# Layer-norm roots and scaling moved from VectorE to GpSimd and ScalarE, and the Gram setup moved into the sort

### What does this kernel compute?

```python
def _layernorm(x, axis=-1, eps=1e-05):
    m = jnp.mean(x, axis=axis, keepdims=True)
    v = jnp.var(x, axis=axis, keepdims=True)
    return (x - m) / jnp.sqrt(v + eps)
...
# _L0_gnn_ref
neighbor_sum = jnp.einsum('bnm,bmd->bnd', adjacency, x)
agg = epsilon * x + neighbor_sum
h = jnp.einsum('bnd,dh->bnh', agg, W1) + b1
h = jax.nn.silu(_rmsnorm(h, rms_weight))
out = jnp.einsum('bnh,hd->bnd', h, W2) + b2
...
x = x + _L0_gnn_ref(_layernorm(x, axis=-1), adj, ...)
x = x + _L0_ffn_ref(_layernorm(x, axis=-1), ...)   # edge softmax over 524288 edges gates four experts
```

### What does the change do?

1. The Gram matrix of W1 and two sums with b1, which the RMS norm needs, are made while VectorE sorts: ScalarE copies the transposed W1 ahead of its counts, and VectorE takes the result in the middle of its key sort. Before, ScalarE copied W1 after its first 16 counts.
2. In steps -1 to 13 VectorE leaves the roots and both normalisations to GpSimd: one power of -0.5 on 128x6, then a subtract-and-multiply for each of the four half tiles.
3. From step 14 on VectorE takes the roots by Newton again and makes -mean*root, and ScalarE applies both normalisations.
4. ScalarE, not VectorE, copies the table rows out of PSUM. TensorE computes the root rows and the RMS sums before the second FFN matmul (it did so after it), and VectorE adds that matmul's result after the bias-and-scale. In step 14 the window positions are made at the step's beginning, not its end. The split of the experts' bias moves from the setup to step 35.

```diff
+        BIAS_STEP = GRAPHS + 3
+        POOLED = COUNT_STEPS
...
+            def normalise(i, p):
+                q = 1 - p
+                pool.wait_ge(s["ms_ready"], i + 3)
+                some(pool, s["rb_in_psum"], i - 2)
+                some(pool, s["xn_ready"], i + 1)
+                some(pool, s["x2n_ready"], i - 4)
+                nc.gpsimd.tensor_tensor(root[:, :], var[:, :], nhalf[:, :], ALU.pow).then_inc(s["root_ready"], 1)
+                pool.wait_ge(s["root_ready"], i + 2)
+                if on(i, 4):
+                    some(pool, s["x2nT_in_psum"], i - 5)
+                    for u in range(2):
+                        last = nc.gpsimd.tensor_scalar(x2n[:, p, u, :], xs[:, 2 * (i - 4) + u, :], mvs[:, q, 1, u, 0:1], root[:, 2 + u:3 + u],
+                                                       ALU.subtract, ALU.mult)
+                    last.then_inc(s["x2n_ready"], 1)
+                some(pool, s["aggT_in_psum"], i)
+                for u in range(2):
+                    last = nc.gpsimd.tensor_scalar(xn[:, q, u, :], xs[:, 2 * (i + 1) + u, :], mvs[:, q, 0, u, 0:1], root[:, u:u + 1],
+                                                   ALU.subtract, ALU.mult)
+                last.then_inc(s["xn_ready"], 1)
+            for i in range(FIRST + 1, POOLED):
+                normalise(i, i % 2)
@@ TensorE, step: window matmuls early; root rows and ss ahead of the second FFN matmul
+                if isinstance(i, int) and i == COUNT_STEPS:
+                    pe.wait_ge(s["above_counted"], P)
+                    pe.wait_ge(s["x1_ready"], i - 3)
+                    pe.wait_ge(s["tb_ready"], i - 4)
+                    nc.tensor.matmul(windows_bank, above[:, :], ident[:, :], start=True, stop=False)
+                    nc.tensor.matmul(windows_bank, ones[0:1, :], list_base[:, :], start=False, stop=True).then_inc(s["above_in_psum"], 1)
...
+                if on(i, 2):
+                    pe.wait_ge(s["root_ready"], i + 2)
+                    some(pe, s["x2nT_ready"], i - 4)
+                    some(pe, s["rb_ready"], i - 2)
+                    for u in range(2):
+                        last = nc.tensor.matmul(ps_R[:, u * P:(u + 1) * P], root[:, 4 + u:5 + u].to_broadcast([P, P]),
+                                                ident[:, :], start=True, stop=True)
+                    last.then_inc(s["rb_in_psum"], 1)
+                if on(i, 1):
+                    pe.wait_ge(s["form_ready"], i)
+                    some(pe, s["ms_ready"], i + 3, None)
+                    some(pe, s["aggT_ready"], i + 1)
+                    for u in range(2):
+                        last = nc.tensor.matmul(ps_Q[:, u:u + 1], form[:, q, u * P:(u + 1) * P], ones[:, 0:1], start=True, stop=True)
+                    last.then_inc(s["ss_in_psum"], 1)
@@ ScalarE, before the counts, and in a step
+            act.wait_ge(s["weights"], 16 * 16)
+            act.wait_ge(s["pool_const"], 2)
+            act.wait_ge(s["w1T_in_psum"], 1)
+            nc.scalar.activation(w1T, bank_T[:, :].rearrange("p (c d) -> p c d", c=HC), ACT.Identity).then_inc(s["w1T_ready"], 1)
...
+                if i == COUNT_STEPS:
+                    act.wait_ge(s["sent_ready"], 1)
+                    act.wait_ge(s["list_pad"], 1)
+                    act.dma_start(lists.rearrange("(p c) one -> p (c one)", p=P), sent.bitcast(i32)).then_inc(s["lists_stored"], 16)
+                if on(i, 5):
+                    act.wait_ge(s["tb_in_psum"], i - 4)
+                    some(act, tb_stored[q], 16 * half(i - 5, q), None)
+                    nc.scalar.activation(tb[:, q, :, :].rearrange("p u c -> p (u c)"), ps_B, ACT.Identity).then_inc(s["tb_ready"], 1)
+                if i == COUNT_STEPS:
+                    act.wait_ge(s["above_in_psum"], 1)
+                    nc.scalar.activation(window_at[:, :], windows_bank, ACT.Identity, scale=0.5).then_inc(s["windows_ready"], 1)
...
+                if on(i, 4) and i >= POOLED:
+                    act.wait_ge(s["centre_ready"], i - POOLED + 1)
+                    some(act, s["x2nT_in_psum"], i - 5)
+                    for u in range(2):
+                        last = nc.scalar.activation(x2n[:, p, u, :], xs[:, 2 * (i - 4) + u, :], ACT.Identity,
+                                                    bias=centre[:, 1, u:u + 1], scale=root[:, 2 + u:3 + u])
+                    last.then_inc(s["x2n_ready"], 1)
...
+                if on(i, -1) and i >= POOLED:
+                    act.wait_ge(s["centre_ready"], i - POOLED + 1)
+                    some(act, s["aggT_in_psum"], i)
+                    for u in range(2):
+                        last = nc.scalar.activation(xn[:, q, u, :], xs[:, 2 * (i + 1) + u, :], ACT.Identity,
+                                                    bias=centre[:, 0, u:u + 1], scale=root[:, u:u + 1])
+                    last.then_inc(s["xn_ready"], 1)
@@ VectorE, the sort before the pipeline
+            take_keys(0, REAL1, range(0, ECOLS // SEG // 2))
+            dve.wait_ge(s["weights"], 16 * 16)
+            dve.wait_ge(s["pool_const"], 2)
+            dve.wait_ge(s["gram_in_psum"], 1)
+            V.tensor_copy(gram[:, :], bank_A[:, 0:D])
+            V.tensor_scalar(cross[:, 0:1], bank_A[:, D:D + 1], 2.0, None, ALU.mult)
+            V.tensor_scalar(cross[:, 1:2], bank_A[:, D + 1:D + 2], H * RMS_EPS, None, ALU.add).then_inc(s["gram_ready"], 1)
+            take_keys(0, REAL1, range(ECOLS // SEG // 2, ECOLS // SEG))
@@ VectorE, step
+                if on(i, -1) or on(i, 4):
+                    last = V.tensor_scalar(var[:, 0:4].rearrange("p (k u) -> p k u", k=2), mvs[:, q, :, :, 1], LN_EPS, None, ALU.add)
+                if on(i, 2):
+                    dve.wait_ge(s["ss_in_psum"], i - 1)
...
-                if on(i, 5):
-                    def table_out():
-                        dve.wait_ge(s["tb_in_psum"], i - 4)
-                        some(dve, tb_stored[q], 16 * half(i - 5, q), None)
-                        V.tensor_copy(tb[:, q, :, :], ps_B.rearrange("p (u c) -> p u c", u=2)).then_inc(s["tb_ready"], 1)
...
+                if FIRST < i < POOLED:
+                    last.then_inc(s["ms_ready"], 1)
+                    for filler in fillers:
+                        filler()
+                elif on(i, -1) or on(i, 2) or on(i, 4):
                     link("ms_ready", i + 3, last)
-                    if peeled:
-                        some(dve, s["rb_in_psum"], i - 2)
-                    rsqrt("newton", var[:, :], root[:, :], nhalf[:, :], newt[:, :], i + 1, fillers).then_inc(s["root_ready"], 1)
+                    some(dve, s["rb_in_psum"], i - 2)
+                    some(dve, s["xn_ready"], i + 1)
+                    some(dve, s["x2n_ready"], i - 4)
+                    rsqrt("newton", var[:, :], root[:, :], nhalf[:, :], newt[:, :], i - POOLED, fillers).then_inc(s["root_ready"], 1)
                     dve.wait_ge(s["root_ready"], i + 2)
+                    V.scalar_tensor_tensor(centre[:, :, :], mvs[:, q, :, :, 0], -1.0, root[:, 0:4].rearrange("p (k u) -> p k u", k=2),
+                                           ALU.mult, ALU.mult).then_inc(s["centre_ready"], 1)
                 else:
                     V.tensor_copy(newt[:, 0:1], var[:, 0:1]).then_inc(s["ms_ready"], 1)
                     for filler in fillers:
                         filler()
-                if on(i, 4):
-                    if peeled:
-                        some(dve, s["x2nT_in_psum"], i - 5)
-                    for u in range(2):
-                        last = V.tensor_scalar(x2n[:, p, u, :], tiles(i - 4)[u], mv2[:, p, u, 0:1], root[:, 4 + u:5 + u], ALU.subtract, ALU.mult)
-                    last.then_inc(s["x2n_ready"], 1)
-                if on(i, -1):
-                    if peeled:
-                        some(dve, s["aggT_in_psum"], i)
-                    for u in range(2):
-                        last = V.tensor_scalar(xn[:, q, u, :], tiles(i + 1)[u], mv[:, q, u, 0:1], root[:, u:u + 1], ALU.subtract, ALU.mult)
-                    last.then_inc(s["xn_ready"], 1)
...
-                if on(i, 3):
-                    xg = xs[:, bass.ds(2 * (i - 3), 2), :]
-                    dve.wait_ge(s["o_in_psum"], i - 2)
-                    V.tensor_tensor(xg, xg, ps_O, ALU.add).then_inc(s["x1_ready"], 1)
...
+                    xg = xs[:, bass.ds(2 * (i - 3), 2), :]
+                    dve.wait_ge(s["o_in_psum"], i - 2)
+                    V.tensor_tensor(xg, xg, ps_O, ALU.add).then_inc(s["x1_ready"], 1)
...
+                if i == BIAS_STEP:
+                    stack(be2_r, be2_parts).then_inc(s["be2_ready"], 1)
```

More of the change, by code:

```diff
@@ L232, in build @@
         st = sb("st", [P, 2, 6])
-        mv = sb("mv", [P, 2, 2, 2])
+        mvs = sb("mvs", [P, 2, 2, 2, 2])
+        centre = sb("centre", [P, 2, 2])
         var = sb("var", [P, 6])
@@ L238, in build @@
         st2 = sb("st2", [P, 2, 6])
-        mv2 = sb("mv2", [P, 2, 2, 2])
         idx = sb("idx", [P, 2], i32)
```

(84 more changed lines are left out.)

### What did one profiled run look like?

The page is one execution under the profiler, slowest core; times in us unless marked ns, Lnnn a source line. Parts: engine busy times, 40 slices in busy tenths (PEclk is TensorE's granted clock), DMA queues, the critical chain, the costliest instruction groups (busy, mean ns, idle before and its releaser), DMA issues. The chain is left out here.

```text
span 1115.6 us, 15948 instructions
## 1 busy us (share of the span) xinstructions
PE 765.8 (69%) x4636; PEld 628.1 (56%) x4636; DVE 897.1 (80%) x3029; ACT 419.0 (38%) x1036; POOL 580.8 (52%) x529
## 2 busy tenths in 40 slices
PE   0002688888989977996999999999997212434323
PEld 0002467777777766875888888888885202121123
DVE  7994999996888886999699970388887788989388
ACT  1004677773333333553555555200000312425223
POOL 2000000004777764047777777788888878787400
PEclk9999988898999996997999999855555565665656
DMA  7000101112222212111222220000000111435401
GB/s 247 0 0 14 43 26 41 38 45 53 54 51 56 56 8 12 58 62 48 79 73 70 81 84 9 9 7 7 7 7 8 9 46 38 121 91 152 110 19 38
DMA packets 72794, 55.14 MB, mean 49 GB/s; under 512 B 32534, under 2 KB 65433, under 8 KB 72732
## 3 DMA queue, kind: packets, MB, share of 16 engines
q1 hardware_dynamic: 56204, 48.72, 13.8%
q0 software_dynamic: 16384, 5.54, 6.1%
q10 hardware_dynamic: 144, 0.20, 0.0%
HBM read 36.65 MB, written 17.76 MB: 49 GB/s over the span
## 5 line engine op out<-in xcount | busy, mean ns | idle before, releaser
L563 POOL DMA_INDIRECT sb_arena<-table,sb_arena x384 | 445.9, 1161 | 168.5 <-issue 116.7
L547 POOL DMA_INDIRECT sb_late<-lists,sb_window_at x128 | 127.9, 999 | 298.2 <-DMA lists<-sb_arena 256.5
L743 PE MATMUL ps_four<-sb_late 128*128 128x64 bf16 x1064 | 138.0, 301 | 3.1 <-DVE sb_late L1396 0.3
L1394 DVE TENSOR_TENSOR sb_late<-sb_far_lo,sb_iota_lo 128x1792 bf16<-128x1792 bf16 x76 | 83.1, 1093 | 69.0 <-PE ps_four L743 66.2
L743 PEld LDWEIGHTS ps_four<-sb_late 128*128 128x128 bf16 x1064 | 122.4, 143 | 18.5 <-DVE sb_late L1396 16.9
L716 PE MATMUL ps_four<-sb_we,sb_arena 128*128 128x128 f32 x1024 | 131.9, 282 | 0.0
L716 PEld LDWEIGHTS ps_four<-sb_we,sb_arena 128*128 128x128 f32 x1024 | 119.7, 192 | 14.7 <-issue 14.7
L708 PE MATMUL ps_H<-sb_x2nT,sb_we 128*128 (+1 forms) x512 | 124.6, 388 | 0.0
L931 ACT ACTIVATE sb_arena<-ps_H,sb_be_c 128x256 f32<-128x256 f32 x256 | 107.2, 471 | 30.5 <-PE ps_H L708 28.6
L708 PEld LDWEIGHTS ps_H<-sb_x2nT,sb_we 128*128 128x128 f32 x512 | 95.1, 196 | 11.0
L859 ACT ACTIVATE sb_arena<-sb_arena,sb_owner_mid 128x368 f32<-128x368 f32 x128 | 76.6, 598 | 52.7 <-DVE sb_arena L1124 49.8
(11 more groups left out here) (279 smaller groups left out, 1406.1 us busy)
## 6 DMA issues: line engine op xcount, KB each, us to landing
outputs<-sb_arena SPq DMA_DIRECT2D x24, 512.0 KB, 2.6
sb_arena<-outputs SPq DMA_DIRECT2D x12, 1024.0 KB, 6.2
sb_arena<-in_adj SPq DMA_DIRECT2D x32, 256.0 KB
sb_arena<-table,sb_arena POOLq DMA_INDIRECT x384, 2.8
sb_x2nT<-in_L_ffn_edge_index SPq DMA_DIRECT2D x8, 512.0 KB, 7.7
sb_xs<-in_x SPq DMA_DIRECT2D x32, 128.0 KB, 2.6
out_x<-sb_xs SPq DMA_DIRECT2D x12, 256.0 KB, 2.6
sb_late<-lists,sb_window_at POOLq DMA_INDIRECT x128
```

The lines of the kernel that those rows point to most:

```text
L547: pool.indirect_dma_start(bk.bitcast(i32)[:, p * WINDOW:(p + 1) * WINDOW], None, lists, bass.IndirectOffsetOnAxis(ap=window_at[:, p:p + 1] ...
L563: pool.indirect_dma_start(rows[:, g, c, o, :], None, table[0:M, :], bass.IndirectOffsetOnAxis(ap=idxT[:, at:at + 1], axis=0), bounds_check ...
L743: last = nc.tensor.matmul(ps_F, hot_lo[k][:, :, c], hot_hi[k][:, :, c], start=(first and c == 0), stop=(end and c == FB - 1))
L1394: V.tensor_tensor(hot_lo[k], far_lo[:, bass.ds(b * FB, FB)].unsqueeze(1).to_broadcast([P, P, FB]), iota_lo[:, :, :], ALU.is_equal)
```

### How long did it take before?

| what | us |
|---|---|
| median of three runs | 1115.24 |
| the profiled execution's own time | 1117.35 |
| its span | 1115.6 |
| first aggregation copied by ScalarE (step 0) | 117.47 |
| VectorE's share of step 14 begins | 251.57 |
| first window fetch begins | 264.37 |
| first work behind the pipeline and the windows | 440.60 |

### What was expected?

The prediction took VectorE to set the pace up to the graph pipeline's end, with everything behind hanging on its tables. From 1115 us it took 19 (setup) and 12 (counting steps), giving 1084 us, range 1069 to 1099.

### What happened to the run time?

The edit cost 2.7% of the run time.

The kernel after takes 1147.1 us, the median of four runs (1137.88 to 1148.32), against 1115.55 us before; the ratio is 1.027 with a 95% interval of 1.021 to 1.032. The profiled execution took 1148.32 us with a span of 1146.6 us. The change was forecast to win 31 us and lost 31.6.

The account below looks back on a forecast made before the run.

Parts of the forecast that it names:

- The shift of the graph pipeline's end: Behind the graph pipeline everything hangs on its tables, so a shift of its end moves the kernel's end about as far.
- The setup: Before the pipeline: VectorE enters some 19 us earlier, first aggregation at about 98 instead of 117.47; 19 us won.
- The later steps: Steps after the counting steps, 174 us: nothing won, as TensorE's 2.05 us second FFN matmul no longer hides under Newton.
- the rival that it named: Strongest slower case: slow GpSimd closes each step's loop; counting steps 12.3 us, later ones 0.3 longer, about 1121; slower got 0.05.
- The path that it did name: Later steps: x1, its statistics and the next roots follow the 2.05 us second FFN matmul, now behind the root rows.
- The counting steps: Fourteen pipeline steps: VectorE loses some 2 us each, ScalarE and TensorE bound them at 9.3 to 9.8, not 10.65; about 12 won.

### Why was the prediction wrong?

The main cause: TensorE's new order put the second FFN matmul (2.05 us) between the root rows (the RMS roots laid out as rows) and the transposes of x2n (the second layer norm's output), and ScalarE's copy of the root rows waits for both, because both results lie in one PSUM bank. VectorE's bias-and-scale waits for that copy; x1 (the residual sum), its statistics, the next roots and so the next root rows follow one behind the other. So a usual later step (steps 14 to 30) grew from 8.43 us to 10.41. With both orders put back in the kernel after, and all else kept, it took 1097.75 us instead of 1147.1; with the transposes alone moved next to the root rows it took 1110.68; and the two orders alone, put into the kernel before, made that 1223.27 instead of 1116.03.

Point by point:

- *The shift of the graph pipeline's end moves the kernel's end as far.* Right: the first work behind the pipeline came 30.7 us later and the span grew by 31.0.
- *The setup wins 19 us.* Right, and a little more: the first aggregation is copied at 97.92 instead of 117.47, and step 0 begins 22.0 us earlier.
- *The later steps win and lose nothing.* This is the step that failed. The prediction saw that the second FFN matmul, now behind the root rows, no longer hides under VectorE's Newton iterations, but priced its place at nothing, and at 0.3 us a step in the rival that it named. It followed only x1 and its statistics behind the matmul. It missed the transposes queued behind it, and that the root rows' copy waits for them: VectorE's wait for that copy rose from 11.2 to 63.0 us over steps 14 to 30, which took 40.1 us longer, and the end of the pipeline another 8.4. With both orders put back these two stretches take 146.9 and 40.7 us, against 149.67 and 39.36 before. The path that it did name was not free either: with x1 put back before the bias-and-scale, and TensorE's order kept, VectorE waited 49.4 us in those steps for the second FFN matmul itself, a usual step took 9.8 to 10.0 us, and the kernel 1124.52.
- *The counting steps (0 to 13) win 12 us: VectorE loses 2 us a step, and ScalarE and TensorE then bound it at 9.3 to 9.8 us.* Wrong, they lost 4.2. VectorE did lose its 2 us a step: in counting steps 7 to 13 its busy time fell from 67.2 us to 53.6. But those seven steps took 75.7 us instead of 72.2, and 71.2 with both orders put back. Two things had been left out. The first is the clock. The 10.65 us that the prediction started from are steps at a granted clock of 0.83 to 0.85 (and its window of 106.5 us holds a little more than ten steps, which take 104.6). Before, a step at 0.98 took 9.98 us:

```profile
core 0: us, PE busy (x) PEld busy (x) DVE busy (x) ACT busy (x) POOL busy (x), PEclk, DMA share, GB/s
190.06:200.71 10.65, 9.11 (x52) 7.73 (x52) 9.87 (x47) 8.12 (x25) 0.00 (x0) 0.85 0.16 42
200.71:210.69 9.98, 8.71 (x53) 7.09 (x53) 9.77 (x47) 8.13 (x25) 0.00 (x0) 0.98 0.16 42
```

  A usual counting step at 1.00 took 10.17 us after the change and 9.93 with the orders put back. So near full clock next to nothing was won. The second is how ScalarE's and TensorE's work hangs together: their busy times had been read as if they could run side by side without gaps. In the kernel after, TensorE's RMS sums wait for ScalarE's aggregation copy (up to 0.4 us of idle time, in five of the seven steps); the second FFN matmul and the x2n transposes stand behind them, and ScalarE copies the root rows only after those, with 14.5 us of waiting in the seven steps. With both orders put back the second FFN matmul waits instead for ScalarE's copy of the table rows, which the change took from VectorE and which stands behind four of ScalarE's counts. Waits in those seven steps, first of the kernel after, then of the one with the orders put back:

```profile
ACT sb_arena L934 <- issue: 14.5, 7, 2.6
```

```profile
PE ps_four L682 <- ACT sb_arena L913: 6.0, 6, 1.4
```

  ScalarE is busy 57 us of the 71.2 to 75.7 in both. That such a ring of ScalarE and TensorE bounds the step is read from these rows and not shown: no run rearranged ScalarE's work or gave the table copy back to VectorE. Steps 0 to 6 took 65.6 us against 64.9 before, and 67.3 with the orders put back; the long steps among them had a granted clock of 0.76 to 0.88, and what else lengthened them stays open.
- *The strongest way to a slower kernel: GpSimd is slow, closes each step's loop, and a counting step takes 12.3 us.* The kernel did get slower, but not by that. GpSimd's power took 1.35 us and its four scalings 3.19, a usual counting step took 10.17, and with GpSimd's work in place and the orders put back the kernel was 18 us faster than before (1097.75 against 1116.03). That gain is about the setup's: the pipeline's end came 22.0 us earlier than before (418.56 against 440.60). That 1097.75 us lies within the forecast range says little for it, since the counting steps' 12 us are missing there too.

### What carries over to other kernels?

When the work of one engine is reordered, list for each moved piece not only what needs its result, but every instruction that waits for anything queued behind it, the waits that only guard a shared PSUM bank included. One such wait can close a ring through three engines, as here; keep the results that share a bank next to each other in TensorE's order. Busy times give a step's floor only if the engines can work side by side, so look for the waits between them before taking work off the busiest one, and compare steps at the same granted clock. A stage in which no engine is near full after the change is a sign of such a ring: follow one step in the timeline from each late instruction to the last of all the waits that the code gives it, above all where the profile calls the idle time "issue".

### What did the runs show of the hardware?

- GpSimd's power of -0.5 on 128x6 took 1347 ns and its subtract-and-multiply on 128x128 took 798 ns, where VectorE had taken 343 ns for the same 128x128 operation before. Lines of the kernel after, GpSimd's groups during the counting steps (busy us, mean ns, idle before):

```profile
L564 POOL TENSOR_SCALAR sb_arena<-sb_xs,sb_mvs,sb_root 128x128 f32<-128x128 f32 x30 | 23.6, 798 | 0.5
L554 POOL TENSOR_TENSOR sb_root<-sb_var,sb_nhalf 128x6 f32<-128x6 f32 x15 | 20.2, 1347 | 160.6 <-DVE sb_var L1296 85.6 <-DVE sb_var L1299 74.9
```

  The Trainium skill's page "GPSIMD Engine Reference", section "Engine selection", says of an elementwise operation with one tensor input that it "is roughly line-rate" on GpSimd; it states no size, and at 128 elements a partition the trace shows 2.3 times VectorE's duration (798 over 343), so the measurement decides here.
- ScalarE's Identity with a scale and a bias from SBUF took 482 to 484 ns on 128x128, but two back to back took 0.88 us together.
- TensorE's granted clock moved between its two levels of 1.2 and 2.4 GHz within one stretch of equal steps. In steps 15 to 30 of the kernel after TensorE had idled 2.2 us in every step; ten of them had 1.00 and took 10.4 to 10.6 us, six had a mean of 0.84 to 0.87 and took 11.6. The second FFN matmul took 3.72 us in step 14 (0.77 over the step) and 2.05 in a usual one. With both orders put back steps 14 to 30 had the upper level throughout (1.00). Why it fell in some steps and not in others stays open.
